# The second attention of a four-stage vision network begins with half of its images

## What was changed

The norm at the start of the second attention is done for one half after the other, each from its own reduction to its own scaling. The first four images are turned and projected at once, at 256 columns. ScalarE copies out head 0 of their queries and the plain queries (`QS`); GpSimd makes the other heads from `QS`, group by group, and also adds the bias `bu1` to the residual, which VectorE did. The second half is turned on TensorE behind group 0's scores; VectorE copies it from PSUM behind group 0's extremes, and TensorE projects it after the turn of group 0's first tile. Its keys, plain queries and values go through VectorE. There are fewer filler matmuls: 1 and 2 in place of 12 and 3 around the projection, 4 in place of 8 behind the first scores, none in place of 3 in group 0.

```diff
@@ -41,15 +41,16 @@
-NORM_BANKS = ((0, 7), (0, 3), (0, 1), (0, 5), (5, 3), (0, 5), (0, 1), (0, 5))
+NORM_BANKS = ((0, 7), (0, 3), (0, 1), (0, 5), (5, 3), (0, 5), (0, 6), (0, 5))
+APART = (6,)
-FILL_KEYS = 3
+FILL_KEYS, FILL_FIRST, FILL_QUERIES = 3, 1, 2
-FILL_HOP, FILL_PROB, FILL_DRAIN = 2, 8, 3
+FILL_HOP, FILL_PROB, FILL_DRAIN = 2, 4, 3
-        KC, YV = (PRD, 0), (PRD, F)
+        KC, YV, QS = (PRD, 0), (PRD, F), (PRD, 2 * F)
...
             top2(1)
+            pool.wait_ge(wd_s, 16)
+            for gr in range(1, GROUPS3):
+                bh, h = divmod(gr, HEADS)
+                pool.wait_ge(qs_ready, bh + 1)
+                pool.tensor_tensor(QC[:, h * F + bh * NPIX:h * F + (bh + 1) * NPIX], view(QS, bh * NPIX, [[1, NPIX]]),
+                                   view(cst, CST["hm"] + h, [[0, NPIX]]), ALU.mult).then_inc(heads_ready, 1)
+            pool.wait_ge(xt_kept, 6)
+            pool.tensor_tensor(view(XT, 0, [[C, NT], [1, C]]), view(XT, 0, [[C, NT], [1, C]]), view(wd, WD["bu1"], [[0, NT], [1, C]]),
+                               ALU.add).then_inc(bu_added, 1)
...
+            def deviations_apart(n, eps, between=None):
+
+                table(ACT.Sqrt)
+                for bh in range(NBH):
+                    act.wait_ge(centred, NBH * n + bh + 1)
+                    act.activation(SQ[:, bh * NPIX:(bh + 1) * NPIX], XN[:, bh * NPIX:(bh + 1) * NPIX],
+                                   ACT.Square).then_inc(sq_made, 1)
+                    bk, at = NORM_SRC[n][bh]
+                    kept = act.activation(XT[:, bh * NPIX:(bh + 1) * NPIX], bk[:, at:at + NPIX], ACT.Copy)
+                    if bh:
+                        kept.then_inc(xt_kept, 1)
+                    act.wait_ge(var_ready, NBH * n + bh + 1)
+                    act.activation(sd[:, 8 * bh:8 * bh + 8], var[:, 8 * bh:8 * bh + 8], ACT.Sqrt, scale=1.0 / C,
+                                   bias=cv(eps, 1)).then_inc(sd_ready, 1)
+                    if bh == 0 and between is not None:
+                        between()
...
-            norm(6, "eps6", then=ACT.Exp)
+            def first_half():
+
+                act.wait_ge(xn_turned, turned(6, 0))
+                act.activation(XNC[:, 0:NPIX], bank[NORM_BANKS[6][0]][:, 0:NPIX], ACT.Copy).then_inc(xnc_ready, 1)
+
+            deviations_apart(6, "eps6", first_half)
+            act.wait_ge(wd_s, 16)
+            act.wait_ge(bqh_ready, 1)
             act.wait_ge(q_done, 3)
-            act.wait_ge(bqh_ready, 1)
-
-            def heads(h):
-                act.activation(QC[:, h * F:(h + 1) * F], bank[7][:, :], ACT.Identity, scale=cv("hm", 1, h),
-                               bias=bqh[:, h:h + 1]).then_inc(qc_ready, 1)
+            act.activation(QC[:, 0:NPIX], bank[4][:, 0:NPIX], ACT.Identity, scale=cv("hm", 1, 0), bias=bqh[:, 0:1]).then_inc(qc_ready, 1)
+            act.activation(view(QS, 0, [[1, NPIX]]), bank[4][:, 0:NPIX], ACT.Identity,
+                           bias=wd[:, WD["bq1"]:WD["bq1"] + 1]).then_inc(qs_ready, 1)
+            table(ACT.Exp)
...
-            for h in range(3):
-                heads(h)
...
             for gr in range(GROUPS3):
                 for i in range(4):
                     probabilities(4 * gr + i)
-                    if gr == 0 and i == 0:
-                        heads(3)
                     if gr and i == 0:
                         weights(gr - 1)
...
-            def norm(n, sums=None, first=0, step=1):
+            def norm(n, sums=None, first=0, step=1, meanwhile=None):
...
+                if n in APART:
+                    for bh in range(NBH):
+                        dve.wait_ge(sums, first + step * bh)
+                        link(dve.tensor_reduce(one(s16, bh), x(bh), AX.X, ALU.add))
+                        dve.scalar_tensor_tensor(of(XN, bh), per_tile(s16, bh), -1.0 / C, x(bh), ALU.mult, ALU.add).then_inc(centred, 1)
+                        dve.wait_ge(sq_made, NBH * n + bh + 1)
+                        dve.tensor_reduce(one(var, bh), of(SQ, bh), AX.X, ALU.add).then_inc(var_ready, 1)
+                        if bh and meanwhile is not None:
+                            meanwhile()
+                        dve.wait_ge(sd_ready, NBH * n + bh + 1)
+                        link(dve.reciprocal(one(rstd, bh), one(sd, bh)))
+                        dve.tensor_tensor(of(XN, bh), of(XN, bh), per_tile(rstd, bh), ALU.mult).then_inc(xn_ready, 1)
+                    dve.wait_ge(xn_ready, NBH * (n + 1))
+                    return
...
-            norm(6, mixed_done, 3)
             dve.wait_ge(wd_s, 16)
             dve.tensor_scalar(bqh[:, :], cv("hm", HEADS), wd[:, WD["bq1"]:WD["bq1"] + 1], None, ALU.mult)\
                .then_inc(bqh_ready, 1)
-            dve.wait_ge(k_done, 3)
-            dve.tensor_scalar(view(KC, 0, [[1, F]]), bank[6][:, :], wd[:, WD["bk1"]:WD["bk1"] + 1], None, ALU.add).then_inc(kc_ready, 1)
-            dve.wait_ge(v_done, 2)
-            dve.wait_ge(km_clear, 1)
-            by_head = lambda t, o, step: view(t, o, [[HC, HEADS], [step, NT], [1, HC]])
-            dve.tensor_tensor(view(VM, 0, [[F + HC, HEADS], [C, NT], [1, HC]]), by_head(bank[5], 0, C),
-                              by_head(wd, WD["bv1"], 0), ALU.add).then_inc(vm_ready, 1)
-            dve.wait_ge(xt_kept, 6)
-            dve.tensor_tensor(tiles(XT), tiles(XT), view(wd, WD["bu1"], [[0, NT], [1, C]]), ALU.add).then_inc(bu_added, 1)
+
+            def keys3(bh):
+
+                dve.wait_ge(k_done, 3 + bh)
+                if bh:
+                    dve.wait_ge(q_done, 4)
+                dve.tensor_scalar(view(KC, bh * NPIX, [[1, NPIX]]), bank[(1, 6)[bh]][:, 0:NPIX], wd[:, WD["bk1"]:WD["bk1"] + 1], None,
+                                  ALU.add).then_inc(kc_ready, 1)
+
+            def values_by_head(bh):
+
+                by_head = lambda t, o, step: view(t, o, [[HC, HEADS], [step, NT // 2], [1, HC]])
+                dve.wait_ge(v_done, 2 + bh)
+                dve.wait_ge(km_clear, 1)
+                dve.tensor_tensor(view(VM, bh * NPIX, [[F + HC, HEADS], [C, NT // 2], [1, HC]]), by_head(bank[(5, 7)[bh]], bh * NPIX, C),
+                                  by_head(wd, WD["bv1"], 0), ALU.add).then_inc(vm_ready, 1)
+
+            def second_half():
+
+                keys3(1)
+                dve.tensor_scalar(view(QS, NPIX, [[1, NPIX]]), bank[6][:, NPIX:F], wd[:, WD["bq1"]:WD["bq1"] + 1], None,
+                                  ALU.add).then_inc(qs_ready, 1)
+                values_by_head(1)
+
+            norm(6, mixed_done, 3, meanwhile=lambda: keys3(0))
+            values_by_head(0)
...
                     extremes(4 * gr + i)
                     if gr and i % 2:
                         weights(4 * gr - 4 + i)
+                if gr == 0:
+                    dve.wait_ge(xn_turned, turned(6, 1))
+                    dve.tensor_copy(XNC[:, NPIX:F], bank[NORM_BANKS[6][1]][:, 0:NPIX]).then_inc(xnc_ready, 1)
                 weights(4 * gr)
+                if gr == 0:
+                    second_half()
...
-            norm(6)
+            def turn_half(bh):
+
+                pe.wait_ge(xn_ready, NBH * 6 + bh + 1)
+                for half in range(2):
+                    g = 2 * bh + half
+                    ins = pe.transpose(bank[NORM_BANKS[6][bh]][:, half * P:(half + 1) * P], XN[:, g * P:(g + 1) * P], ident)
+                ins.then_inc(xn_turned, 1)
+
+            def project3(bh, keys, queries, values):
+
+                mine = XNC[:, bh * NPIX:(bh + 1) * NPIX]
+                pe.wait_ge(xnc_ready, 11 + bh)
+                pe.matmul(keys, w_(wd, WD["k1"]), mine, start=True, stop=True, skip_group_check=True).then_inc(k_done, 1)
+                pe.matmul(queries, w_(wd, WD["q1"]), mine, start=True, stop=True, skip_group_check=True).then_inc(q_done, 1)
+                for half in range(2):
+                    g = 2 * bh + half
+                    ins = pe.matmul(values[:, half * P:(half + 1) * P], XNC[:, g * P:(g + 1) * P], w_(wd, WD["v1"]), start=True,
+                                    stop=True, skip_group_check=True)
+                ins.then_inc(v_done, 1)
+
+            keep_warm(bank[0], FILL_FIRST)
+            turn_half(0)
+            keep_warm(bank[5], FILL_QUERIES)
             pe.wait_ge(wd_s, 16)
-            project(wd, {"q": WD["q1"], "k": WD["k1"], "v": WD["v1"]}, (bank[6], bank[7], bank[5]), bank[4])
+            project3(0, bank[1][:, 0:NPIX], bank[4][:, 0:NPIX], bank[5][:, 0:NPIX])
 
             def scores3(gr):
 
                 bh, h = divmod(gr, HEADS)
-                if bh == 0:
-                    pe.wait_ge(qc_ready, 2 + h + 1)
-                if gr == 0:
-                    pe.wait_ge(kc_ready, 1)
+                if gr:
+                    pe.wait_ge(heads_ready, gr)
+                else:
+                    pe.wait_ge(qc_ready, 3)
+                if h == 0:
+                    pe.wait_ge(kc_ready, bh + 1)
                 for j in range(2):
...
```

(14 more changed lines are left out.)

## What the kernel has to compute

```python
def _ln_c(v, eps=1e-06):
    m = jnp.mean(v, axis=1, keepdims=True)
    s = jnp.var(v, axis=1, keepdims=True)
    return (v - m) / jnp.sqrt(s + eps)

def _L3_conv_ref(x, Wk, bk, Wq, bq, Wv, bv, Wu, bu, pos_enc):
    ...
    keys = _conv1x1(x, Wk, bk).reshape(b, h, hc, n)
    queries = _conv1x1(x, Wq, bq).reshape(b, h, hc, n)
    values = _conv1x1(x, Wv, bv).reshape(b, h, hc, n)
    att = jnp.einsum('bhck,bhcq->bhkq', keys, queries) * scale
    att = att + pos_enc[:, idx][None]
    att = jax.nn.softmax(att, axis=-2)
    out = jnp.einsum('bhck,bhkq->bhcq', values, att).reshape(b, e, ny, nx)
    return _conv1x1(out, Wu, bu)

x = x + _L3_conv_ref(_ln_c(x), L3_conv_Wk, ...)
```

## Baseline

| what | before |
|---|---|
| time, median of 3 (us) | 421.05 (420.99 to 421.25) |
| profiled execution: its own time, its span (us) | 421.98, 420.2 |
| busy share PE, DVE, ACT, POOL | 91%, 79%, 69%, 40% |
| mean granted clock of TensorE, as a share of full speed | 0.983 |
| chain that ended last: PE, DVE, ACT, POOL | 32%, 28%, 22%, 10% |

### Profiler output for the unedited kernel

The page is one execution under the profiler, slowest core; times in us unless marked ns, Lnnn a source line. Parts: engine busy times, 40 slices in busy tenths (PEclk is TensorE's granted clock), DMA queues, the critical chain, the costliest instruction groups (busy, mean ns, idle before and its releaser), DMA issues.

```text
span 420.2 us, 9885 instructions
## 1 busy us (share of the span) xinstructions
PE 382.7 (91%) x4014; PEld 262.8 (63%) x4014; DVE 332.3 (79%) x660; ACT 289.1 (69%) x514; POOL 166.0 (40%) x138
## 2 busy tenths in 40 slices
PE   6789999989899898989999989899999999999897
PEld 5576942223237756666777657577678687666575
DVE  3869698899974486999999577999996676999551
ACT  4845286998946469898760588997822617999471
POOL 5001400000000059799998277999994050000000
PEclk9988999999999999999999999999999799999999
DMA  7300040000006000000000000000000000000000
GB/s 305 130 2 0 2 96 2 2 0 2 2 15 260 2 2 2 2 2 2 2 0 2 2 2 2 2 2 2 2 2 1 2 2 0 3 2 2 2 2 27
DMA packets 1630, 9.29 MB, mean 22 GB/s; under 512 B 209, under 2 KB 977, under 8 KB 1105
## 3 DMA queue, kind: packets, MB, share of 16 engines
q1 hardware_dynamic: 1440, 8.59, 5.7%
q10 hardware_dynamic: 144, 0.07, 0.1%
HBM read 7.40 MB, written 0.26 MB: 18 GB/s over the span
## 4 chain that ended last, share of the span: by engine, by line
PE 32%; DVE 28%; ACT 22%; POOL 10%; issue 7%; DMA 1%; DVEq 0%; SPq 0%; ACTq 0%; POOLq 0%
ACT RINGS L662 7%; PE bank L1385 6%; DVE wb L968 4%; PE bank L1116 4%; POOL wb L371 4%; ACT RINGS L590 3%; PE bank L1463 3%; DVE RINGS L874 2%; ACT RINGS L593 2%; DVE PRD L968 2%; DVE RINGS L865 2%; POOL PRD L371 2%; PE bank L1374 2%; PE bank L1446 2%; DVE SMT L995 2%
## 5 line engine op out<-in xcount | busy, mean ns | idle before, releaser
L1463 PE MATMUL bank<-VB,RINGS 64*128 64x144 f32 x1152 | 93.3, 298 | 5.7 <-DVE VB L959 1.8
L1463 PEld LDWEIGHTS bank<-VB,RINGS 64*128 64x128 f32 x1152 | 75.6, 186 | 27.7 <-issue 10.7
L1116 PE MATMUL bank<-cst 128*128 128x128 f32 x442 | 62.5, 284 | 0.0
L1116 PEld LDWEIGHTS bank<-cst 128*128 128x128 f32 x442 | 55.7, 195 | 6.1 <-issue 3.7
L354 POOL TENSOR_TENSOR HY<-OM,cst 128x324 f32<-128x324 f32 x16 | 11.5, 747 | 116.4 <-DVE LXA L921 112.5
L968 DVE TENSOR_TENSOR PRD<-bank,HY 128x864 f32<-128x864 f32 x48 | 50.0, 1050 | 6.4 <-PE bank L1463 6.4
L590 ACT ACTIVATE RINGS<-bank,cst 128x768 f32<-128x768 f32 x48 | 42.5, 886 | 17.0 <-PE bank L1446 16.9
L968 DVE TENSOR_TENSOR wb<-bank,HY 128x864 f32<-128x864 f32 x48 | 50.3, 1049 | 4.3 <-PE bank L1463 4.3
L593 ACT ACTIVATE RINGS<-RINGS,cst 128x768 f32<-128x768 f32 x48 | 44.9, 936 | 1.6
L531 ACT ACTIVATE RINGS<-PRD,wb 128x2048 f32<-128x2048 f32 (+1 forms) x21 | 39.5, 1920 | 4.5 <-PE bank L1385 3.4
L1385 PE MATMUL bank<-RINGS,cst 128*32 128x512 f32 x336 | 39.7, 594 | 2.4 <-DVE RINGS L874 2.0
(11 more groups left out here) (277 smaller groups left out, 714.9 us busy)
## 6 DMA issues: line engine op xcount, KB each, us to landing
wd<-in_wd SPq DMA_DIRECT2D x1, 2793.0 KB, 10.8
wb<-in_wb SPq DMA_DIRECT2D x1, 2112.0 KB, 10.2
wc<-in_wc SPq DMA_DIRECT2D x1, 1027.0 KB, 12.2
cst<-in_cst SPq DMA_DIRECT2D x1, 766.0 KB, 5.6
PRD<-PRD SPq DMA_DIRECT2D x1, 324.0 KB, 3.4
PRD<-PRD SPq DMA_DIRECT2D x1, 323.9 KB, 4.7
PRD<-PRD SPq DMA_DIRECT2D x1, 323.8 KB, 5.5
XC<-in_x SPq DMA_DIRECT2D x2, 128.0 KB, 2.4
```

The source lines that it names most:

```text
L1116: pe.matmul(bk[:, 0:P], ident, ident, start=True, stop=True)
L1463: ins = pe.matmul(view(bank[q % 2 * 2 + gp], k3 * NR, [[3 * NR, 2 * CG], [1, NR]]), view(HX, b % 2 * HXN + (3 * t + k3) * NPIX + half * P, ...
```

## Timing with the edit

Run time stayed within half a per cent, down by 0.46%.

The changed kernel takes 419.31 us (median of 8) against 421.15 us for the kernel before (median of 8 runs of the same comparison): a ratio of 0.9954, 95% interval 0.9941 to 0.9966, or 1.84 us faster by the medians. The forecast was 417.9 us in a range of 416.5 to 420.0; the direction was right and the gain, some 3.2 us, too large.

The account below looks back on a forecast made before the run. VectorE, ScalarE and TensorE were held balanced, so only the loop's start could move: first exponential 4.9 us earlier, part given back, sum minus 3.4, less 0.3 for waits, giving 417.9 us, range 416.5 to 420.0.

Parts of the forecast that it names:

- The bound: Second attention: VectorE, ScalarE and TensorE balanced (30.55, 30.48, 31.37 of 32 us), so only the loop's start can move.
- small waits: In the balanced loop that carries the gain to the end: waits take 0.3 us of the 3.4 us.
- The give-back: Before group 1's scores: second half copied (0.4), projected (1.6), scored (1.1); group 1's first extremes at about 356.0, against 359.42.
- The mis-sized term: Start of the second attention up to group 1's first extremes: comes earlier, sum minus 3.4 us.
- The first half's chain: From 343.44: bias product, reduction, centring, square, variance, root, reciprocal and scaling, about 2.9 us, finishing near 346.3.
- the bias product: VectorE's small product at the head of the first half's norm: 0.2 of about 2.9 us.
- turning and copying: Transposing and copying the first half after its norm, before the projections: estimated at 0.9 us.
- the norm ends as TensorE comes free: First half's scaling finishes near 346.3, just when TensorE becomes available.
- The rival: Fewer filler matmuls drop the granted clock during one group, doubling some 4.4 us of TensorE work: about 422.1 us; slower 0.08.
- GpSimd's heads: In the second attention's groups: GpSimd prepares heads a group ahead; no cost was given.

## Looking back

### Why the forecast was right in direction and too large in size

The main cause of the measured gain is that the first four images no longer wait for the other four: with the halves normalised and projected one after the other, ScalarE's first exponential comes 8.69 us after VectorE's last addition ahead of the norm, against 12.54 in a second trace of the kernel before, taken later and with the clock at full speed throughout: 3.85 us earlier. The work on the second half, which now lies inside group 0, takes more than half of that back: with its copy, projections and evictions left out the kernel took 417.47 us, and group 1 started 2.13 us earlier. The balance, by the traces:

| step, from VectorE's last addition | before | after | gain |
|---|---|---|---|
| to the first exponential | 12.54 | 8.69 | 3.85 |
| from there to group 1's first extremes | 3.56 | 5.09 | -1.53 |
| from there to the end | 60.77 | 60.77 | 0.00 |
| sum | 76.87 | 74.55 | 2.32 |

Of the first line, 2.25 us are gained up to the first projection (7.12 us after the last addition before, 4.87 after), by not waiting for the other half. The other 1.60 us lie between the projection and the exponential: the projections are half as wide, and fillers that stood on the chain ahead of the first scores are gone. In that trace of the kernel before they are this row of the chain:

```profile
352.59 0.67 PE bank L1116 x6
```

So up to 0.67 us may be had without splitting the halves; this is read from the chain, and no run drops those fillers alone. The second line holds two things: taking heads off ScalarE and fillers off TensorE shortens group 0 by 0.66 us (with that part of the change alone the kernel took 420.77 us, a ratio of 0.9981), and the second half lengthens it by about 2.2 us.

- The bound. The forecast held that only the start of the balanced loop can move and that the loop then carries the gain to the end. That was right: from group 1's first extremes to the end the traces show 60.78 before and 60.77 after, with the same busy times in the loop (TensorE 31.37 of 32 us, VectorE 30.55). The 0.3 us that the forecast set aside for small waits were not lost there; by luck they cover a part of what the start was over-estimated by.
- The give-back. It was forecast that group 1's first extremes come 5.0 us after the first exponential, at about 356.0, behind one copy, the second projection and the scores. They came 5.09 us after it, and the second half's copy, projections and scores follow each other almost without a gap on the chain. Mechanism and place were right. That they came at 356.03 is luck: the changed execution reached the last addition 0.69 us earlier than the one that the forecast's times were read from, and lost about as much behind it.
- The mis-sized term. The stretch from the last addition to group 1's first extremes was forecast to shrink by 3.4 us, and it shrank by 2.32. Two errors make up the 1.1 us: 0.72 us in the changed kernel's stretch, and 0.38 us in that of the kernel before.
- The first error: 13.78 us were measured where the forecast's times imply 356.0 - 342.94 = 13.06. The first half's chain was put at 2.9 us from the end of the last addition, with 0.2 for the bias product. Of the 0.72 us, 0.31 is the bias product: it took 0.69 us beside GpSimd's additions, not 0.23, and the first sum started 1.01 us after the last addition instead of the 0.70 that the forecast implies. With the product moved up the kernel took 418.76 us, and by its trace the start came 0.60 us earlier. The rest lies in small steps: the norm took 2.80 us rather than 2.7, turning and copying 1.06 (346.06 to 347.12) rather than 0.9, and the forecast's own terms add up to 349.2 for the first scores where it wrote 349.0. It also held that the norm ends as TensorE comes free; TensorE stood idle for 0.89 us before the first half's turn.
- The second error: the times were read from one execution of the kernel before in which TensorE's granted clock was 0.60 in 330 to 335 and 0.72 in 335 to 340 (part of the time at 1.2 GHz, the rest at 2.4). Here are these two stretches in it, and then in the execution of the second trace, where the clock was 1.00; the columns are microseconds, busy time of PE, PEld, DVE, ACT and POOL, and the granted clock.

```profile
330.00:335.00 5.00, 5.00 (x29) 3.84 (x30) 2.89 (x10) 3.14 (x7) 0.00 (x0) 0.60 0.00 0
335.00:340.00 5.00, 4.63 (x29) 3.07 (x28) 4.76 (x11) 1.71 (x5) 2.27 (x3) 0.72 0.00 0
...
330.00:335.00 5.00, 5.00 (x40) 3.64 (x44) 3.18 (x11) 4.12 (x8) 0.00 (x0) 1.00 0.00 0
335.00:340.00 5.00, 3.98 (x29) 3.06 (x26) 4.79 (x10) 1.76 (x3) 2.58 (x3) 1.00 0.00 0
```

In the 5 us ahead of these, TensorE was busy for 4.10 us at a clock of 1.00 in both executions, so why the clock fell in one of them stays open. The matmuls that feed the sums then began at 341.00 without a wait, against 339.70 behind waits for GpSimd, and the second half was summed 3.18 us after the last addition, against 2.80:

```profile
341.00 1.06 PE L1261 MATMUL bank<-RINGS,cst 128*128 128x128 f32 x8
...
339.70 1.16 PE L1261 MATMUL bank<-RINGS,cst 128*128 128x128 f32 x8 [0.66 <-POOL RINGS L387]
```

A lateness of that execution was taken for a property of the kernel. The change does take away most of such a lateness where there is one: in the trace without the second half's projection the clock was again 0.60 and 0.72 there, and the first exponential came 8.76 us after the last addition, against 8.69 at 1.00, where the kernel before lost 0.37 us (12.91 against 12.54). But not every execution has it.

- The rival. The fear was that fewer fillers let TensorE's granted clock fall to its lower level, 1.2 GHz, for a group, which would have given about 422.1 us. It did not: the clock stays at 1.00, the 2.4 GHz level, from 343 to the end, though TensorE was busy for 4.70 of 6.03 us in group 0 where before it had been busy all the time. The forecast had also named no cost for GpSimd's heads, and there is none on the chain: in group 0 VectorE's extremes follow each other every 0.34 to 0.35 us with and without them.

What stays open is the difference between 2.32 us by these traces and 1.84 us by the medians; the interval of the times, 1.4 to 2.5 us, holds both. The executions themselves spread by as much: at a mean granted clock of 1.00 three of the changed kernel's eight have spans of 416.8 to 417.1 us, and six of 19 of the kernel before, in the later comparison, 418.9 to 419.6. Their means differ by 2.3 us.

### What to carry to other kernels

Letting half of the data through a serial prologue is worth what the first consumer gains, less the other half's prologue where it lands; here 3.85 us less about 2.2. The second term was paid although TensorE stood idle for 1.33 of 6.03 us in group 0, since the copy and the projection stand in order ahead of group 1's scores; the second half is not needed before group 4, and whether its work would cost less in a later group no run shows. Before a gain is computed from absolute times, look at the granted clock ahead of the stretch, measure from an event that both versions share, and take a second trace before a few tenths of a microsecond are read from one. A tiny instruction put at the head of a chain costs what it waits for, not what it took elsewhere: look at what the neighbouring engine does at the new place.

### What the runs showed of the hardware

A VectorE product of 128x4 elements, with operands and result in SBUF, took 0.69 us while GpSimd was adding and 0.23 us when GpSimd was idle. The first two rows are of the changed kernel: GpSimd's last two additions end at 341.73 + 1.59 = 343.32, the product starts at 342.66 and ends at 343.35. The third is the same product in the kernel before, where GpSimd's additions were over.

```profile
341.73 1.59 POOL L389 TENSOR_TENSOR RINGS<-RINGS 128x256 f32<-128x256 f32 x2
342.66 0.69 DVE L1095 TENSOR_SCALAR bqh<-cst,wd 128x4 f32<-128x4 f32 x1
...
349.41 0.23 DVE L1052 TENSOR_SCALAR bqh<-cst,wd 128x4 f32<-128x4 f32 x1
```

The product ends with GpSimd's instruction, as if it had waited for it; in the kernel without the second half's projection it took 0.69 us again and ended 0.03 us behind GpSimd again (344.09 and 344.06). The Trainium skill, page "SBUF — State Buffer", section "Who interferes with whom", says that VectorE and GpSimd share a pair of SBUF ports as an exclusive lock, that `tensor_scalar` can run in a mode of VectorE that takes the pair, and that whichever engine comes second is then blocked for the whole instruction of the other. The traces agree with that (0.69 against 0.23 us), though they do not show the mode. The Trainium skill also says there that instructions of VectorE outside the two-port modes with at most one SBUF input do not contend; the extremes and copies out of PSUM, which kept their 0.42 and 0.69 us beside GpSimd's heads, agree. Not every instruction beside GpSimd is held up so: the addition of 128x256 elements just ahead of the product, with both inputs in SBUF, took 0.49 us while GpSimd was adding, against 0.42 us for the norm's scaling of that size with GpSimd idle.
